# Gated sparse-expert block on eight cores: expert weights loaded, rounded and split in four parts, the last two within the first expert steps; the gate's split moved off VectorE

## The chip, the cores and the metric

The kernel runs on one Trainium2 chip, on 8 cores that do not talk to each other: each core takes 4 of the 32 images. The metric is device time in microseconds, that of the slowest core. The times of the kernel before are 94.26, 93.84 and 93.91 us, median 93.91 us.

## What is computed

The input is x, 32 images of 16x16 pixels with 64 channels. Cut to what matters:

```python
x = x + conv_ref(layernorm_channels(x))          # per image: covariance of a 64 x 256 view, its matrix
                                                 # square root by Newton steps, mean of it -> 64 numbers,
                                                 # two 3x3 convolutions on a 1x1 picture (centre taps),
                                                 # relu, sigmoid; the result scales the image
t = tokens(x)                                    # 1024 tokens of 64 numbers per core
logits = layernorm(t) @ gate_w + gate_b          # 16 experts
dispatch = the two largest shares, renormalised, zero elsewhere
h1, h2 = layernorm(t) @ w1[e], layernorm(t) @ w2[e]          # for all 16 experts e
t = t + sum_e dispatch[:, e] * ((silu(h1) * h2) @ w3[e])
```

Products of tokens with w1, w2 and the gate are made in two terms: a matrix is rounded to a shorter float32 type ("high"), the rest is kept beside it ("low"), and TensorE multiplies with both.

## The kernel before

The 4 images of a core are two pairs (c or q is 0 or 1), 512 tokens each. Five engines run five instruction streams written out in the file, tied together by semaphores only; each engine takes its stream strictly in its written order.

**The opening stages** are named stages (STATS, CENTRE, ..., KEEP_SQUARE0, NEXT_W0, ..., POOLED, ..., LOGITS, ..., WEIGHTS). The table `PLACES` (lines 44 to 57) gives each stage a place for pair 0 and one for pair 1; `stage_order` (line 69) sorts all by place, and every engine walks through that one list and issues the stages that are its own. So the place of a stage says what it stands behind on its engine. The covariance root of a pair is a serial chain that goes around three engines: KEEP_SQUARE on ScalarE (line 361) copies a product out of PSUM, TensorE multiplies (NEXT_W), VectorE forms the next matrix (NEXT_T, line 512), TensorE squares it (SQUARE_T), and ScalarE copies again. KEEP_W_VECTOR (line 517) on VectorE and T_VECTOR on TensorE end the chain, POOLED, CONV1, CONV2, TANH, GATED follow.

**The weights** w1 and w2 (1 MB each in SBUF, since each lies in both halves of the partitions) are fetched by SyncE, in one transfer per half (line 260); small parameters follow on the same queue (lines 263 to 269), then w3. They are rounded in 8 parts of 4 experts, w1 and w2 in turn: ROUND on ScalarE (line 401, waits for the transfer), SPLIT on GpSimd (line 326, waits for its ROUND, adds one to the semaphore `w_split`). The gate's own rounding and split (lines 445 and 447) are two VectorE instructions, placed behind stage KEEP_W1 of pair 1.

**The expert steps**: 16 steps n, 8 per pair, two experts e in each. On TensorE a step is `expand(n)` (8 matmuls of 512 columns, lines 768 and 769) and then `project(n-1)` (line 781). ScalarE does two SiLUs (line 414), VectorE two products (line 585) and `weigh` (line 598), which multiplies by the dispatch weights, and GpSimd adds up (`accumulate`, lines 332 and 335). Ahead of expand(0), (2), (4) and (6) TensorE waits for 2, 4, 6 and 8 SPLITs (line 761). The token stages of pair 1 are done within these steps: the table `LATE` gives each the step after whose main work it is issued, with its engine's order inside the step fixed by the loop: on GpSimd, late stages of step n and then accumulate(n). WEIGHTS of pair 1 is at n = 3 in that table, FIRST at n = 5. `project(n)` needs `weigh` of n-2 or later, and weigh(n) needs the dispatch weights that went through DRAM (lines 274 and 279). `warm` (line 743) are matmuls without a result that are issued ahead of the steps.

Of the kernel before, what the change touches and what calls it, by code (L numbers as in the profile page):

```python
# [23 lines left out]
P = 128  # L24
# [30 lines left out]
          "LOW": (205,), "TOKENS": (212,), "KEEP_TOKENS_LEFT": (218,), "KEEP_TOKENS_RIGHT": (218,), "LOGITS": (224,), "KEEP_LOGITS": (233,),  # L55
          "TOP": (238,), "PLACES": (243,), "SHARE": (248,), "FIRST": (251,), "WEIGHTS": (256,), "ROUND": (43, 72, 77, 82, 89, 96, 107, 118),
          "SPLIT": (50, 79, 96, 108, 120, 132, 145, 157)}

LATE = {"TOKEN_STATS": 0, "TOKEN_AGGREGATE": 0, "TOKEN_INVERSE": 0, "TOKEN_CENTRE": 1, "TOKEN_NORMALISE": 1, "HIGH": 2, "LOW": 2,
        "TOKENS": 3, "KEEP_TOKENS_LEFT": 3, "KEEP_TOKENS_RIGHT": 3, "LOGITS": 4, "KEEP_LOGITS": 4, "TOP": 4, "PLACES": 5, "SHARE": 5,  # L60
        "FIRST": 5, "WEIGHTS": 3}
SPLIT_GATE_AFTER = ("KEEP_W1", 1)

# [11 lines left out]
def build(nc, x, conv_w1, conv_b1, conv_w2, conv_b2, gate_w, gate_b, ffn_w1, ffn_w2, ffn_w3, out):  # L75
# [6 lines left out]
    with ExitStack() as ctx:  # L82
# [89 lines left out]
        x_in = [sem(f"x_in{c}") for c in range(PAIRS)]  # L172
        w1_in, w2_in = [sem(f"w1_in{h}") for h in range(2)], [sem(f"w2_in{h}") for h in range(2)]
        w3_in, gb_in, cb2_in = sem("w3_in"), sem("gb_in"), sem("cb2_in")
# [80 lines left out]
        def _(sp):  # L255
            for c in range(PAIRS):
                sp.dma_start(xs[:, c, :], x_v[:, c, :]).then_inc(x_in[c], 16)
            for raw, w, arrived in ((w1_raw, ffn_w1, w1_in), (w2_raw, ffn_w2, w2_in)):
                for h, part in enumerate(halves):
                    sp.dma_start(raw[part, :, :], w.rearrange("e c h -> c e h")).then_inc(arrived[h], 16)  # L260

            for h, part in enumerate(halves):
                sp.dma_start(cw1[part, :], conv_w1[1, 1, :, :]).then_inc(cw1_in[h], 16)
                sp.dma_start(cb1[part, :], conv_b1.rearrange("(c o) -> c o", o=1)).then_inc(cb1_in[h], 16)
                sp.dma_start(cw2[part, :], conv_w2[1, 1, :, :]).then_inc(cw2_in[h], 16)
            sp.dma_start(cb2[:, :], conv_b2.partition_broadcast(P)).then_inc(cb2_in, 16)
            for h, part in enumerate(halves):
                sp.dma_start(gw[part, :], gate_w).then_inc(gw_in[h], 16)
            sp.dma_start(gb[:, :], gate_b.partition_broadcast(P)).then_inc(gb_in, 16)
            sp.dma_start(w3[:, :, :], ffn_w3.rearrange("e h o -> h e o")).then_inc(w3_in, 16)  # L270
# [16 lines left out]
        def _(pool):  # L287
# [6 lines left out]
            for e in range(E):  # L294
                nc.gpsimd.memset(expert[:, e:e + 1], float(e)).then_inc(consts, 1)

            def stage_of(stage, c):
# [14 lines left out]
                elif stage == "WEIGHTS":  # L312
# [6 lines left out]
                    pool.wait_ge(first_weighed, 2 * (c + 1))  # L319
                    nc.gpsimd.tensor_tensor(dtok[:, c].rearrange("p e j -> p j e"), first[:, c, 0], first[:, c, 1], ALU.add).then_inc(dispatch_made, 1)  # L320
                elif stage == "SPLIT":

                    raw, high, low = ((w1_raw, w1h, w1l), (w2_raw, w2h, w2l))[c % 2]
                    part = parts[c // 2]
                    pool.wait_ge(w_rounded, c + 1)
                    nc.gpsimd.tensor_tensor(low[:, part, :], raw[:, part, :], high[:, part, :].bitcast(F32), ALU.subtract).then_inc(w_split, 1)  # L326
# [12 lines left out]
            for n in range(STEPS - LAST_STEPS):  # L339
                for stage, c in late:  # L340
                    if LATE[stage] == n:
                        stage_of(stage, c)
                accumulate(n)

        @block.scalar
        def _(act):
            def stage_of(stage, c):
# [42 lines left out]
                elif stage == "SHARE":  # L390

                    act.wait_ge(gap_made, c + 1)
                    nc.scalar.activation(share_tanh[:, c, :], gap[:, c, :], ACT.Tanh, scale=0.5).then_inc(share_tanh_made, 1)

                elif stage == "ROUND":

                    raw, high, arrived = ((w1_raw, w1h, w1_in), (w2_raw, w2h, w2_in))[c % 2]
                    part = parts[c // 2]
                    for h in range(2):
                        act.wait_ge(arrived[h], 16)  # L400
                    nc.scalar.activation(high[:, part, :], raw[:, part, :], ACT.Copy).then_inc(w_rounded, 1)  # L401
# [5 lines left out]
            def silu(n):  # L407
                for e in range(2):
# [6 lines left out]
                    if e == 0 and n in AT_DISPATCH:  # L415
                        keep_dispatch(AT_DISPATCH.index(n))

            act.wait_ge(consts, 1)
            nc.scalar.activation(table[:], half[:], ACT.Silu).then_inc(table_loaded, 1)
            for stage, c in order:  # L420
                stage_of(stage, c)
            for n in range(STEPS):
                silu(n)
                for stage, c in late:
                    if LATE[stage] == n:
                        stage_of(stage, c)

        @block.vector
        def _(dve):
# [10 lines left out]
            nc.vector.tensor_scalar(eye15[:], eye[:], 1.5, None, ALU.mult).then_inc(eyes_made, 1)  # L440

            def split_gate():
                for h in range(2):
                    dve.wait_ge(gw_in[h], 16)
                nc.vector.tensor_copy(gw_parts[:, 0, :], gw[:]).then_inc(gw_split, 1)  # L445
                dve.wait_ge(gw_split, 1)
                nc.vector.tensor_tensor(gw_parts[:, 1, :], gw[:], gw_parts[:, 0, :].bitcast(F32), ALU.subtract).then_inc(gw_split, 1)  # L447

# [167 lines left out]
            for stage, c in order:  # L616
                stage_of(stage, c)
                if (stage, c) == SPLIT_GATE_AFTER:
                    split_gate()
            for n in range(STEPS):  # L620
# [236 lines left out]
```

## Time and profile before

| | |
|---|---|
| median of three runs | 93.91 us |
| span of the profiled execution, slowest core (core 0) | 92.2 us |
| spans of the 8 cores | 89.5 to 92.2 us |
| TensorE busy | 76.5 us (83%) |
| VectorE busy | 58.8 us (64%) |
| GpSimd busy | 35.0 us (38%) |
| ScalarE busy | 33.0 us (36%) |

The profile gives one execution's span, from its first to its last instruction; the time of a run also holds what lies around it, 93.91 - 92.2 = 1.7 us by the median. All times below are microseconds from the start of that span. First expert matmul: 33.26. In the tables of the trace PE is TensorE, DVE VectorE, ACT ScalarE, POOL GpSimd, SPq the queue of SyncE, and L768 is line 768.

### The profile page before, as it was taken

The page shows a single profiled execution, that of the slowest core. Times are in us where ns is not written, and L with a number is a line of the kernel's source. Part 1 is how long each engine was busy: PE and PEld are TensorE (multiplying, and loading weights), DVE is VectorE, ACT ScalarE, POOL GpSimd, SP SyncE. Part 2 cuts the span into 40 slices and gives each one's busy share as a digit, 9 for nine tenths or more (in the row PEclk, how much of TensorE's full clock was granted, in tenths as well). Part 3 has the DMA queues.
Part 4 walks back from the last instruction along what each step waited for, and adds up shares of the span by engine and source line. Part 5 has one row for each costly group of instructions (what it writes and reads, how often), then busy time and mean ns, then how long its engine had stood idle before and what let it go on. Part 6 is the DMA issues. An engine that isn't in the chain of part 4 may idle for free.

```text
span 92.2 us, 1364 instructions; the slowest of 8 cores (89.5 to 92.2 us)
## 1 busy us (share of the span) xinstructions
PE 76.5 (83%) x395; PEld 46.7 (51%) x395; DVE 58.8 (64%) x194; ACT 33.0 (36%) x84; POOL 35.0 (38%) x60
## 2 busy tenths in 40 slices
PE   0059456490999999999995999999999999999990
PEld 0016144370985687744561744654475447445480
DVE  5777244159356757887736699558756865677650
ACT  6031153981311505435542235622552253335000
POOL 5145070999905003050003257732911355145000
PEclk9999999999999999999999999999999999999999
DMA  2599991182000000003399920005599920000011
GB/s 48 155 218 212 214 182 29 19 190 40 7 0 0 4 0 0 0 14 114 48 270 209 220 56 7 0 14 81 106 279 199 213 39 0 0 0 0 0 57 57
DMA packets 10135, 7.60 MB, mean 83 GB/s; under 512 B 3344, under 2 KB 8080, under 8 KB 10128
## 3 DMA queue, kind: packets, MB, share of 16 engines
q1 hardware_dynamic: 10128, 7.52, 38.7%
q8 instruction: 3, 0.05, 0.2%
q14 instruction: 4, 0.03, 0.1%
HBM read 7.19 MB, written 0.33 MB: 82 GB/s over the span
## 4 chain that ended last, share of the span: by engine, by line
PE 60%; DMA 19%; SPq 7%; DVE 5%; ACT 3%; issue 2%; ACTq 0%; DVEq 0%
PE bank L768 16%; PE bank L781 14%; PE bank L769 14%; DMA w_raw<-in_L_ffn_w 10%; DMA disp<-dispatch 7%; PE bank L640 5%; PE bank L743 5%; SPq L260 4%; PE bank L801 3%; DMA dispatch<-dT 2%; SPq L279 2%; ACT w1h L401 2%; PE bank L733 1%; DVE gw_parts L447 1%; DVE gw_parts L445 1%
## 5 line engine op out<-in xcount | busy, mean ns | idle before, releaser
L414 ACT ACTIVATE s_buf<-bank 128x512 f32<-128x512 f32 x32 | 19.1, 598 | 27.3 <-PE bank L769 27.3
L585 DVE TENSOR_TENSOR g_buf<-s_buf,bank 128x512 f32<-128x512 f32 x32 | 21.7, 685 | 9.3 <-ACT s_buf L414 8.5
L781 PE MATMUL bank<-g_buf,w 128*64 128x512 f32 x64 | 17.3, 617 | 0.9 <-DVE t_buf L598 0.9
L335 POOL TENSOR_TENSOR acc<-acc,t_buf 128x512 f32<-128x512 f32 x10 | 12.9, 1286 | 13.3 <-DVE t_buf L598 12.9
L768 PE MATMUL bank<-xst,w1h 128*128 128x512 f32 x32 | 15.1, 470 | 0.0
L598 DVE TENSOR_TENSOR t_buf<-bank,disp 128x512 f32<-128x512 f32 x16 | 10.9, 688 | 4.2 <-PE bank L781 1.9
L768 PE MATMUL bank<-xst,w2h 128*128 128x512 f32 x32 | 13.3, 417 | 0.0
L769 PE MATMUL bank<-xst,w1l 128*128 128x512 f32 x32 | 13.3, 416 | 0.0
L769 PE MATMUL bank<-xst,w2l 128*128 128x512 f32 x32 | 13.0, 407 | 0.0
L768 PEld LDWEIGHTS bank<-xst,w1h 128*128 128x128 f32 x32 | 6.4, 200 | 10.0 <-DVE g_buf L585 7.3
L332 POOL TENSOR_TENSOR acc<-t_buf 128x512 f32<-128x512 f32 x2 | 2.6, 1280 | 13.5 <-DVE t_buf L598 13.5
L768 PEld LDWEIGHTS bank<-xst,w2h 128*128 128x128 f32 x32 | 6.4, 201 | 1.6
L769 PEld LDWEIGHTS bank<-xst,w2l 128*128 128x128 f32 x32 | 6.4, 201 | 1.6
L769 PEld LDWEIGHTS bank<-xst,w1l 128*128 128x128 f32 x32 | 6.5, 202 | 0.8
L781 PEld LDWEIGHTS bank<-g_buf,w 128*64 128x64 f32 x64 | 3.2, 134 | 6.5 <-issue 6.1
L649 PE MATMUL bank<-ident,xn 128*128 128x128 f32 x4 | 1.7, 463 | 5.6 <-DVE xn L469 5.5
L326 POOL TENSOR_TENSOR w1l<-w_raw,w1h 128x512 fp32r<-128x512 f32 x4 | 5.1, 1267 | 3.4 <-ACT w1h L401 3.4
L326 POOL TENSOR_TENSOR w2l<-w_raw,w2h 128x512 fp32r<-128x512 f32 x4 | 5.1, 1268 | 2.5 <-ACT w2h L401 2.5
L311 POOL TENSOR_TENSOR rstd<-spread,minus_half 128x2 f32<-128x2 f32 x4 | 2.8, 720 | 5.7 <-DVE spread L460 5.7
L743 PE MATMUL bank<-w1h 128*128 128x512 f32 x9 | 4.9, 679 | 0.0
L512 DVE SCALAR_TENSOR_TENSOR cT<-bank,eye 128x64 f32<-128x64 f32 x6 | 1.3, 225 | 4.7 <-PE bank L640 4.6
L303 POOL TENSOR_TENSOR rstd<-spread,minus_half 128x2 f32<-128x2 f32 x4 | 2.8, 708 | 3.6 <-DVE spread L460 3.6
(118 smaller groups left out, 95.6 us busy)
## 6 DMA issues: line engine op xcount, KB each, us to landing
disp<-dispatch SPq DMA_DIRECT2D x4, 640.0 KB, 10.0
w_raw<-in_L_ffn_w SPq DMA_DIRECT2D x4, 512.0 KB, 9.1
disp<-dispatch SPq DMA_DIRECT2D x4, 256.0 KB, 6.2
w<-in_L_ffn_w SPq DMA_DIRECT2D x1, 512.0 KB, 5.5
disp<-dispatch SPq DMA_DIRECT2D x4, 128.0 KB, 3.6
xs<-in_x SPq DMA_DIRECT2D x2, 128.0 KB, 2.3
out<-o_buf SPq DMA_DIRECT2D x2, 128.0 KB, 1.8
cw<-in_L_conv_w SPq DMA_DIRECT2D x4, 16.0 KB, 4.1
```

Source lines behind the costliest of these rows:

```text
L260: sp.dma_start(raw[part, :, :], w.rearrange("e c h -> c e h")).then_inc(arrived[h], 16)
L303: nc.gpsimd.tensor_tensor(rstd[:, c, own], spread[:, c, own], minus_half[:, own], ALU.pow).then_inc(rstd_made, 1)
L326: nc.gpsimd.tensor_tensor(low[:, part, :], raw[:, part, :], high[:, part, :].bitcast(F32), ALU.subtract).then_inc(w_split, 1)
L335: nc.gpsimd.tensor_tensor(acc[:, q, :], acc[:, q, :], t_buf[:, n % T_BUFS, :], ALU.add).then_inc(accumulated, 1)
L414: nc.scalar.activation(s_buf[:, e, :], ps_h1[e][:, :], ACT.Silu).then_inc(silu_done, 1)
L585: nc.vector.tensor_tensor(g_buf[:, n % 2, e, :], s_buf[:, e, :], ps_h2[e][:, :], ALU.mult).then_inc(hidden_made, 1)
L598: nc.vector.tensor_tensor(t_buf[:, n % T_BUFS, :], ps_y[n % 2][:, :], disp[:, q, k, :], ALU.mult).then_inc(weighed, 1)
L640: last = nc.tensor.matmul(to[image, :], left[image, :], right[image, :], start=start, stop=stop)
L743: nc.tensor.matmul(bank[3][:, 0:W_EXPERTS * HID], w1h[:, 0, :], w1h[:, parts[0], :].rearrange("p e h -> p (e h)"), start=True, stop=True)
L768: nc.tensor.matmul(to[e][:, :], high[:, i, :], xst[:, q, :], start=True, stop=False)
L769: nc.tensor.matmul(to[e][:, :], low[:, i, :], xst[:, q, :], start=False, stop=True).then_inc(made, 1)
L781: last = nc.tensor.matmul(ps_y[n % 2][part, :], w3[:, 2 * (n % EP) + e, :], g_buf[:, n % 2, e, :], start=True, stop=True)
```

## The change

1. SyncE fetches w1 and w2 in four parts of 4 experts: 16 transfers of 128 KB in place of 4 of 512 KB, in the order w1, w2 of part 0, w1, w2 of part 1, then the convolution weights, then parts 2 and 3, then w3.
2. The other small transfers leave SyncE: cb2 and gb are issued by GpSimd behind its first memsets, gw and cb1 (two halves each) by ScalarE ahead of everything.
3. ROUND 0 to 3 and SPLIT 0 to 3 (parts 0 and 1) stay among the opening stages, at other places; ROUND and SPLIT 4, 5, 6, 7 are issued in expert steps n = 0, 1, 2, 3, on ScalarE behind the SiLUs and late stages of the step, on GpSimd behind the late stages of the step and ahead of accumulate(n).
4. The gate's rounding goes to ScalarE and its split to GpSimd, at place 45 of pair 0.

```diff
-          ... "ROUND": (43, 72, 77, 82, 89, 96, 107, 118),
-          "SPLIT": (50, 79, 96, 108, 120, 132, 145, 157)}
+          ... "SPLIT_GATE": (45,), "ROUND": (44, 56, 75, 95), "SPLIT": (59, 67, 80, 100)}
...
-SPLIT_GATE_AFTER = ("KEEP_W1", 1)
+LATE_WEIGHTS = {0: (4,), 1: (5,), 2: (6,), 3: (7,)}
...
-            for raw, w, arrived in ((w1_raw, ffn_w1, w1_in), (w2_raw, ffn_w2, w2_in)):
-                for h, part in enumerate(halves):
-                    sp.dma_start(raw[part, :, :], w.rearrange("e c h -> c e h")).then_inc(arrived[h], 16)
...
+            for i, own in enumerate(parts):
+                for raw, w, arrived in ((w1_raw, ffn_w1, w1_in), (w2_raw, ffn_w2, w2_in)):
+                    for h, part in enumerate(halves):
+                        sp.dma_start(raw[part, own, :], w[own].rearrange("e c h -> c e h")).then_inc(arrived[i][h], 16)
+                if i == 1:
+                    for h, part in enumerate(halves):
+                        sp.dma_start(cw1[part, :], conv_w1[1, 1, :, :]).then_inc(cw1_in[h], 16)
+                        sp.dma_start(cw2[part, :], conv_w2[1, 1, :, :]).then_inc(cw2_in[h], 16)
...
+            pool.dma_start(cb2[:, :], conv_b2.partition_broadcast(P)).then_inc(cb2_in, 16)
+            pool.dma_start(gb[:, :], gate_b.partition_broadcast(P)).then_inc(gb_in, 16)
...
+                elif stage == "SPLIT_GATE":
+                    pool.wait_ge(gw_split, 1)
+                    nc.gpsimd.tensor_tensor(gw_parts[:, 1, :], gw[:], gw_parts[:, 0, :].bitcast(F32), ALU.subtract).then_inc(gw_split, 1)
...
@@ GpSimd, expert steps
                 for stage, c in late:
                     if LATE[stage] == n:
                         stage_of(stage, c)
+                for c in LATE_WEIGHTS.get(n, ()):
+                    stage_of("SPLIT", c)
                 accumulate(n)
...
@@ ScalarE
+                elif stage == "SPLIT_GATE":
+                    for h in range(2):
+                        act.wait_ge(gw_in[h], 16)
+                    nc.scalar.activation(gw_parts[:, 0, :], gw[:], ACT.Copy).then_inc(gw_split, 1)
...
-                        act.wait_ge(arrived[h], 16)
+                        act.wait_ge(arrived[c // 2][h], 16)
...
+            for h, part in enumerate(halves):
+                act.dma_start(gw[part, :], gate_w).then_inc(gw_in[h], 16)
+                act.dma_start(cb1[part, :], conv_b1.rearrange("(c o) -> c o", o=1)).then_inc(cb1_in[h], 16)
...
                 for stage, c in late:
                     if LATE[stage] == n:
                         stage_of(stage, c)
+                for c in LATE_WEIGHTS.get(n, ()):
+                    stage_of("ROUND", c)
...
@@ VectorE
-                if (stage, c) == SPLIT_GATE_AFTER:
-                    split_gate()
```

## Rows read from the trace of the kernel before

**Rows 1.** The page, the chain that ended last: shares of the span by line.

```profile
PE bank L768 16%; PE bank L781 14%; PE bank L769 14%; DMA w_raw<-in_L_ffn_w 10%; DMA disp<-dispatch 7%; PE bank L640 5%; PE bank L743 5%; SPq L260 4%; PE bank L801 3%; DMA dispatch<-dT 2%; SPq L279 2%; ACT w1h L401 2%; PE bank L733 1%; DVE gw_parts L447 1%; DVE gw_parts L445 1%
```

**Rows 2.** Waits, 0 to 34 us: engine and line, releaser, total, times, longest.

```profile
ACT w1h L401 <- DMA w_raw<-in_L_ffn_w: 3.6, 1, 3.6
...
ACT w2h L401 <- DMA w_raw<-in_L_ffn_w: 2.5, 1, 2.5
```

**Rows 3.** Timeline, 8 to 13 us: start, duration, engine, line, operation [idle before].

```profile
8.47 0.29 DVE L469 TENSOR_TENSOR xn<-xn,rstd 128x128 f32<-128x128 f32 x1 [0.29 <-POOL rstd L303]
...
11.10 0.63 ACT L401 ACTIVATE w1h<-w_raw 128x512 fp32r<-128x512 f32 x1 [3.57 <-DMA w_raw<-in_L_ffn_w]
11.64 0.40 ACT L351 ACTIVATE squares<-xn 128x256 f32<-128x256 f32 x1
...
12.62 0.20 ACT L361 ACTIVATE cS<-bank 128x64 f32<-128x64 f32 x1
```

**Rows 4.** Timeline, 14 to 17 us: SQUARE_T1 of pair 0 and the copy behind it.

```profile
14.41 0.48 PE L640 MATMUL bank<-cT 64*64 64x65 f32 x4
...
16.97 0.20 ACT L361 ACTIVATE cS<-bank 128x64 f32<-128x64 f32 x1
```

**Rows 5.** Timeline, 20 to 24 us: the gate's split on VectorE and its neighbours.

```profile
20.32 1.27 POOL L326 TENSOR_TENSOR w1l<-w_raw,w1h 128x512 fp32r<-128x512 f32 x1
...
20.43 1.18 DVE L445 CAST gw_parts<-gw 128x16 fp32r<-128x16 f32 x1
...
20.97 0.22 ACT L361 ACTIVATE cS<-bank 128x64 f32<-128x64 f32 x1 [0.38 <-PE bank L640]
...
21.64 1.19 DVE L447 TENSOR_TENSOR gw_parts<-gw,gw_parts 128x16 fp32r<-128x16 f32 x1
...
22.75 0.14 DVE L517 COPY w_vec<-bank 128x1 f32<-128x1 f32 x1
...
23.05 0.38 PE L640 MATMUL bank<-w_vec,cS 64*64 64x1 f32 x4 [2.12 <-DVE w_vec L517]
```

**Rows 6.** Timeline (SyncE's issues, GpSimd's first power) and transfers: KB each, median landing.

```profile
1.65 6.70 SPq L260 DMA_DIRECT2D w_raw<-in_L_ffn_w  x4
...
4.25 1.40 POOL L303 TENSOR_TENSOR rstd<-spread,minus_half 128x2 f32<-128x2 f32 x2 [2.17 <-DVE spread L460]
...
disp<-dispatch SPq DMA_DIRECT2D x4, 128.0 KB, 3.6
```

**Rows 7.** Timeline, 44 to 50 us: weigh(0), first matmul of expand(4), weigh(1).

```profile
44.28 0.69 DVE L598 TENSOR_TENSOR t_buf<-bank,disp 128x512 f32<-128x512 f32 x1 [0.42 <-issue]
...
46.94 0.47 PE L768 MATMUL bank<-xst,w1h 128*128 128x512 f32 x1
...
49.13 0.69 DVE L598 TENSOR_TENSOR t_buf<-bank,disp 128x512 f32<-128x512 f32 x1 [1.56 <-DMA disp<-dispatch]
```

**Rows 8.** Timeline, 54 to 57 us (expand(6), WEIGHTS of pair 1); a group of the page.

```profile
54.50 0.50 PE L768 MATMUL bank<-xst,w1h 128*128 128x512 f32 x1
...
55.81 0.54 POOL L317 TENSOR_TENSOR first<-first,shares 128x64 f32<-128x64 f32 x2 [1.24 <-DVE shares L576]
...
56.43 0.33 POOL L320 TENSOR_TENSOR dtok<-first 128x64 f32<-128x64 f32 x1
...
L326 POOL TENSOR_TENSOR w2l<-w_raw,w2h 128x512 fp32r<-128x512 f32 x4 | 5.1, 1268 | 2.5 <-ACT w2h L401 2.5
```

**Rows 9.** The chain in order of time, core 0: one 512-column matmul early and one late.

```profile
34.46 0.43 PE bank L768
...
55.46 0.23 PE bank L769
```

**Rows 10.** Stretches: busy by engine, PEclk is granted clock; cores 1 and 3.

```profile
31.90:35.20 3.30, 3.30 (x10) 2.72 (x10) 2.61 (x20) 0.76 (x3) 0.41 (x2) 0.50 0.00 0
...
88.40:90.20 1.80, 0.00 (x0) 0.00 (x0) 0.09 (x1) 0.00 (x0) 0.00 (x0) 1.00 0.21 73
90.30:90.70 0.40, 0.00 (x0) 0.00 (x0) 0.00 (x0) 0.00 (x0) 0.00 (x0) 0.50 0.00 0
```

More of the change, by code:

```diff
@@ L55 @@
           "LOW": (205,), "TOKENS": (212,), "KEEP_TOKENS_LEFT": (218,), "KEEP_TOKENS_RIGHT": (218,), "LOGITS": (224,), "KEEP_LOGITS": (233,),
-          "TOP": (238,), "PLACES": (243,), "SHARE": (248,), "FIRST": (251,), "WEIGHTS": (256,), "ROUND": (43, 72, 77, 82, 89, 96, 107, 118),
-          "SPLIT": (50, 79, 96, 108, 120, 132, 145, 157)}
+          "TOP": (238,), "PLACES": (243,), "SHARE": (248,), "FIRST": (251,), "WEIGHTS": (256,), "SPLIT_GATE": (45,), "ROUND": (44, 56, 75, 95), "SPLIT": (59, 67, 80, 100)}
 LATE = {"TOKEN_STATS": 0, "TOKEN_AGGREGATE": 0, "TOKEN_INVERSE": 0, "TOKEN_CENTRE": 1, "TOKEN_NORMALISE": 1, "HIGH": 2, "LOW": 2,
@@ L172, in build @@
         x_in = [sem(f"x_in{c}") for c in range(PAIRS)]
-        w1_in, w2_in = [sem(f"w1_in{h}") for h in range(2)], [sem(f"w2_in{h}") for h in range(2)]
+        w1_in, w2_in = ([[sem(f"{name}_in{i}_{h}") for h in range(2)] for i in range(W_PARTS)] for name in ("w1", "w2"))
         w3_in, gb_in, cb2_in = sem("w3_in"), sem("gb_in"), sem("cb2_in")
@@ L257, in _ @@
                 sp.dma_start(xs[:, c, :], x_v[:, c, :]).then_inc(x_in[c], 16)
-            for raw, w, arrived in ((w1_raw, ffn_w1, w1_in), (w2_raw, ffn_w2, w2_in)):
-                for h, part in enumerate(halves):
-                    sp.dma_start(raw[part, :, :], w.rearrange("e c h -> c e h")).then_inc(arrived[h], 16)
[L262 to L269, printed above, removed]
+            for i, own in enumerate(parts):
[6 more added lines that the diff above has]
+                        sp.dma_start(cw2[part, :], conv_w2[1, 1, :, :]).then_inc(cw2_in[h], 16)
             sp.dma_start(w3[:, :, :], ffn_w3.rearrange("e h o -> h e o")).then_inc(w3_in, 16)
@@ L440, in _ @@
             nc.vector.tensor_scalar(eye15[:], eye[:], 1.5, None, ALU.mult).then_inc(eyes_made, 1)
[L442 to L447, printed above, removed]
             def row_statistics(c, done):
```

## The prediction

> **What bounds the kernel now.** I read the chain that ended last first, then the waits of the opening, then the timeline around each line that the change touches, and the granted clock last. The chain by line [rows 1] has two regimes. In the expert steps it is TensorE: lines 768, 769 and 781 hold 44% of the span, and from 50 us on nothing else appears in it but the tail. Ahead of the first expert matmul (33.26) it runs through the fetch of w1 and w2 (10% plus 4% for issuing), the ROUNDs of ScalarE and the gate's split on VectorE. So a microsecond taken from the opening is a microsecond of the end, unless the steps get a wait of their own, and a wait of TensorE in the steps is paid in full.
>
> The waits show where the opening stands still: ScalarE waits 3.6 us for w1 and 2.5 us for w2 [rows 2]. It is needed in every turn of the root's chain, and it is in-order.
>
> **Part by part, the opening.** (a) Before, ROUND 0 waits until 11.10, and SQUARES of pair 1 stands behind it at 11.64 although its input was there at 8.47 + 0.29 = 8.76; KEEP_SQUARE0 of pair 0 comes 0.98 us behind SQUARES, at 12.62 [rows 3]. With parts, ROUND 0 is done ahead of 8.8, SQUARES starts at 8.80, and ROUND 1, new between the two, adds 0.54 (the spacing 11.64 - 11.10): KEEP_SQUARE0 at 8.80 + 0.98 + 0.54 = 10.32. Gain 2.3 us, for both pairs, since the copies of pair 1 stand ahead of it.
>
> (b) SQUARE_T1 of pair 0 ends at 14.41 + 0.48 = 14.89, its copy runs at 16.97 [rows 4], because ROUND 1 (waiting for w2), 2 and 3 are ahead. After, only ROUND 2 is ahead, and there is over a microsecond for its 0.6. Gain 16.97 - 14.95 = 2.0 us.
>
> (c) The two gate instructions on VectorE last 1.18 and 1.19 us for 16 columns [rows 5]. Each ends when a GpSimd split ends (20.32 + 1.27 = 21.59): the two engines can't be in SBUF together there. KEEP_W_VECTOR stands behind them and runs at 22.75, and TensorE has idled 2.12 us for it; NEXT_W2 of pair 1, whose input was kept at 20.97 + 0.22 = 21.19, is queued behind that. Gain 2.0 us on pair 1, the later pair. The new forms (a ScalarE copy of 16 columns, bounded by the 0.14 to 0.20 us of its smallest and its 64-column copies, and a GpSimd subtract, at most the 0.33 us of the 64-column add [rows 8]) lie at 8.2 to 8.7 us, where ROUND 0 and SPLIT 0 leave room.
>
> Sum 6.3 us. I take off 0.3: SPLITs now run from 8.7 to 13 us beside NORMALISE, ROW_TERMS and KEEP of pair 1, and rows 5 show that a VectorE instruction on SBUF data alone may then wait for a split. **Opening: 6.0 us, bounds 4.5 and 6.5.**
>
> Does the data arrive? The four old issues took 6.70 us for 2 MB [rows 6], so a 128 KB transfer costs some 0.42 us of issue if it goes by bytes; the first two of them took 0.7 each, which I take. A 128 KB transfer lands 3.6 us from issue. Second halves are issued at 2.35 (w1 part 0), 3.7, 5.0 and 6.3 us and land by 6.0, 7.3, 8.6 and 9.9; ROUND 0 to 3 want them at 7.5, 9.2, 10.6 and 13.5. Covered by 1.5 us or more. ScalarE's four issues (2.4 us at the 0.6 us that SyncE pays) and its table load (1.28 us) end at 4.6, its first work was at 6.01.
>
> GpSimd's two issues have no row. Lower bound nothing: GpSimd idles 2.17 us ahead of its first power at 4.25 [rows 6]. The nearest rows are SyncE's issues of 0.6 us, two of them fit. Upper bound, at SyncE's slowest (2.4 us each, when its queue was full): 4.8 - 2.2 = 2.6 us late for everything. I take 0; the bounds of the opening hold 1.5 of it.
>
> Here a rule speaks against the change. The Trainium skill, DMA: Bandwidth & Descriptors, SWDGE vs HWDGE vs iDMA, says that GpSimd builds the descriptors of its transfers in software, into SBUF, and can be shut out there by VectorE; the same page's specifications give about 1 us for such a transfer's first byte against 0.6. By 1 us each the two issues would fill 2.0 of the 2.17 us, and the sum would not move. No row here shows it.
>
> **The steps.** ROUND 4 to 7 on ScalarE (0.61 us each) fall into pauses of 0.8 us or more behind the second SiLU; ROUND 7 pushes a SiLU by 0.3 us, while VectorE waits for the dispatch weights until 49.13 anyway [rows 7]. Nothing. With the times of before: SPLIT 4 runs at 40.4, may hold back NORMALISE of pair 1 by up to 1.3 us, and that is swallowed by the same wait (1.56 us). SPLIT 5 stands behind accumulate(0), that is behind weigh(0), which ends at 44.97, and ends at 46.25; expand(4) wants it at 46.94 [rows 7]. Just in time. If it were late by up to a microsecond, the 1.1 us that TensorE idles ahead of 49.97 would cover it.
>
> SPLIT 7 is the expensive one. GpSimd issues it in step 3 behind the late stage WEIGHTS of pair 1. That stage waits for VectorE's FIRST of step 5 and runs from 55.81 to 56.43 + 0.33 = 56.76 [rows 8]. So SPLIT 7, ready to run since 48 us, ends at 56.8 + 1.27 = 58.1. TensorE wants all eight splits ahead of expand(6), which began at 54.50. Queued behind that wait are project(5), the transpose of the dispatch weights of pair 1 and all the rest. **Stall 58.1 - 54.5 = 3.6 us**, bounds 3.4 and 4.0, and nothing behind gives it back, since TensorE has no pause after 51 us.
>
> **The clock.** TensorE idles longer here than anywhere in its steps. At the end of the run core 3 fell to 0.50 of the clock (1.2 GHz) between 90.2 and 90.3, 2 us after its last matmul; and core 1 was at 0.50 for 31.90 to 35.20 after a thin stretch, while its matmuls were dense [rows 10]. A 512-column matmul takes 0.43 us at the low level and 0.23 at the high [rows 9]. If the clock falls in or just behind the stall and stays down as long as it did on core 1, 3.3 us of dense work: 3.3 x (1 - 0.23/0.43) = 1.5 us. Bounds: 0 (the fall does not come) and twice that less what lies in the pause, 2.6. I take 1.5, since core 1's is the nearest stretch.
>
> Sum for the profiled execution: 92.2 - 6.0 + 3.6 + 1.5 = 91.3 us of span, and with the 1.7 us around it **93.0 us**.
>
> **Rivals.**
> *The clock holds.* Core 0 had 1.00 for the 3 us behind its last work. Then 93.0 - 1.5 = 91.5 us. Against it: on the five cores whose span reaches far enough the fall came within 3 us. 0.15.
>
> *Issue time per transfer, not per byte (slower).* If each of the 16 weight issues costs what each of the 4 did, 6.70/4 = 1.68 us, part 1 of w1 is issued by 11.7 and lands near 13.7, and part 1 of w2 by 15.1 and near 17. ROUND 2 then holds KEEP_SQUARE1 up to 14.3 (for 12.6) and ROUND 3 holds KEEP_SQUARE2 until 17.7 (for 14.5). The opening gains 6.0 - 3.2 = 2.8 us and the time is 96.2. It decides from about 1.0 us per issue. Against it: the first two took 0.7 each; the longer ones came when the queue was full of bytes. 0.12, with a GpSimd that is late by its upper bound (95.6) in it 0.17.
>
> *No stall.* If GpSimd's WEIGHTS did not stand ahead of SPLIT 7, 93.9 - 6.0 = 87.9 us. The written order speaks plainly against it. 0.04.
>
> **How the numbers follow.** The forecast has 0.64, with its own range 92.2 to 94.1 (opening 5.5 to 6.3, stall 3.5 to 3.8, clock 1.2 to 2.2). A measurement of this kernel can tell about 0.5% from no change, that is 0.47 us: faster is below 93.44. Of the 0.64, 0.44 lies below, 0.15 within, 0.05 above. Faster 0.44 + 0.15 + 0.04 = 0.63, same 0.15, slower 0.05 + 0.17 = 0.22. The range 91.4 to 95.3 takes in the second case and part of the slow one, and leaves the last out.
>
> **What would show it.** First expert matmul at 27.2 (33.26 before). No wait of ScalarE on w_raw above 0.3 us. KEEP_W_VECTOR of pair 0 at once behind its matmul. One idle piece of TensorE of 3.6 us ahead of expand(6), released by GpSimd line 326 behind WEIGHTS, at about 48.5 us. Behind it matmuls of 0.43 us for some 3 us and a granted clock of 0.50. I am wrong if ScalarE still waits for weights, if the first power on GpSimd comes later than 4.3, or if TensorE doesn't stand ahead of expand(6).

## The result, and the profile after

The changed kernel takes 96.18 us, median of 4 runs (95.05 to 96.6), beside 93.88 us for the kernel before on the same chip (4 runs, 93.51 to 94.26). The ratio is 1.0175, with the 95% interval 1.0097 to 1.0254: slower, by 1.0 to 2.5%. That ratio is smaller than that of the medians, 1.0245, because it goes by the fast runs alone (95.05 and 95.88 us after), and the other two lie over 1.5% above the fastest and count as slow. The forecast was 93.0 us, faster; the range ended at 95.3.

The profiled execution of the kernel after lasts 94.7 us on its slowest core, core 4, 2.5 us more than the 92.2 of before. In the line numbers of after, 770 and 771 are the expand matmuls (768 and 769 before), 783 is project, 407 is ROUND, 326 is SPLIT, 400 and 320 are the gate's rounding and split.

First the parts of the page that answer to rows 1: the chain that ended last by line, two rows of its queues, and the row of the weights' transfers (KB each, median us from issue to landing).

```profile
span 94.7 us, 1376 instructions; the slowest of 8 cores (90.5 to 94.7 us)
...
q1 hardware_dynamic: 9712, 7.47, 36.2%
q0 software_dynamic: 64, 0.04, 4.2%
...
PE bank L783 12%; PE bank L770 12%; PE bank L771 10%; PE bank L803 2%; POOL w2l L326 1%; DVE o_buf L617 1%; PE bank L792 1%; POOL first L314 1%; POOL dtok L317 0%; PE bank L755 0%; DVE shares L580 0%; POOLq L334 0%
...
w_raw<-in_L_ffn_w SPq DMA_DIRECT2D x16, 128.0 KB, 3.8
```

GpSimd's line 326 stands in the chain now: TensorE waits for a split. And the new queue of GpSimd (q0) moved 0.04 MB in 64 packets that took 4.2% of sixteen engines' span, that is 0.042 x 16 x 94.7 = 64 us of engine time, 1.0 us for each packet. The queue that brings the weights used 36.2% for 7.47 MB.

The waits of core 4 between 0 and 34 us (engine and line, releaser: total, times, longest), which answer to rows 2:

```profile
ACT w1h L407 <- DMA w_raw<-in_L_ffn_w: 4.8, 1, 4.8
POOL gw_parts L320 <- ACT gw_parts L400: 4.7, 1, 4.7
```

The timeline of the opening, same core (start, duration, engine, line, operation, idle before and its releaser), answers to rows 3, 5 and 6:

```profile
1.65 8.55 SPq L260 DMA_DIRECT2D w_raw<-in_L_ffn_w  x8
2.16 0.73 POOL L291 DMA_DIRECT2D cb<-in_L_conv_b  x1
2.89 0.54 POOL L292 DMA_DIRECT2D gb<-in_L_ffn_gate_b  x1
4.20 1.41 POOL L300 TENSOR_TENSOR rstd<-spread,minus_half 128x2 f32<-128x2 f32 x2 [0.78 <-DVE spread L464]
...
12.25 0.63 ACT L407 ACTIVATE w1h<-w_raw 128x512 fp32r<-128x512 f32 x1 [4.76 <-DMA w_raw<-in_L_ffn_w]
...
13.06 0.22 POOL L320 TENSOR_TENSOR gw_parts<-gw,gw_parts 128x16 fp32r<-128x16 f32 x1 [4.67 <-ACT gw_parts L400]
13.29 0.61 ACT L407 ACTIVATE w2h<-w_raw 128x512 fp32r<-128x512 f32 x1
14.39 0.20 ACT L363 ACTIVATE cS<-bank 128x64 f32<-128x64 f32 x1
...
20.12 0.16 DVE L521 COPY w_vec<-bank 128x1 f32<-128x1 f32 x1
```

ROUND 0 needs a quarter of the bytes that it needed before and runs at 12.25, later than the 11.10 of [rows 3]. (On the eight cores it runs at 9.22 to 12.25.) The first copy of the root's chain, KEEP_SQUARE0, comes at 14.39 instead of 12.62, and the gate's split on GpSimd, which waits for ScalarE's rounding, stands idle for 4.7 us on the way. GpSimd spent 0.73 and 0.54 us on issuing its two transfers and started its first power at 4.20, no later than before [rows 6]. SyncE's first eight issues of weights stretched over 8.55 us, where the whole 2 MB took 6.70 before [rows 6]. What is gained comes afterwards: KEEP_W_VECTOR runs at 20.12, with no gate instruction of VectorE ahead of it.

The expert steps, same core, answer to rows 7 and 8:

```profile
30.89 0.77 PE L770 MATMUL bank<-xst,w1h 128*128 128x512 f32 x1
...
45.70 0.62 ACT L407 ACTIVATE w2h<-w_raw 128x512 fp32r<-128x512 f32 x1
...
52.94 0.23 DVE L580 TENSOR_SCALAR shares<-share_tanh 128x4 f32<-128x4 f32 x2
53.25 0.54 POOL L314 TENSOR_TENSOR first<-first,shares 128x64 f32<-128x64 f32 x2 [1.24 <-DVE shares L580]
53.87 0.32 POOL L317 TENSOR_TENSOR dtok<-first 128x64 f32<-128x64 f32 x1
54.15 1.26 POOL L326 TENSOR_TENSOR w2l<-w_raw,w2h 128x512 fp32r<-128x512 f32 x1
55.46 0.50 PE L770 MATMUL bank<-xst,w1h 128*128 128x512 f32 x1 [3.45 <-POOL w2l L326]
```

And stretches of core 4 (from:to, length, busy time and count on PE, PEld, DVE, ACT and POOL, then granted clock, DMA share, GB/s):

```profile
4.00:9.00 5.00, 3.45 (x20) 2.03 (x20) 3.96 (x21) 2.09 (x7) 2.78 (x4) 1.00 0.92 44
52.00:55.40 3.40, 0.01 (x1) 0.00 (x0) 1.73 (x14) 0.20 (x1) 2.09 (x6) 1.00 0.01 2
55.50:56.60 1.10, 1.10 (x5) 0.89 (x6) 0.00 (x0) 0.38 (x1) 1.10 (x1) 0.93 0.00 0
56.70:60.10 3.40, 3.40 (x10) 1.13 (x8) 1.97 (x3) 0.72 (x2) 0.19 (x1) 0.54 0.01 2
60.20:91.00 30.80, 30.80 (x132) 16.85 (x132) 20.37 (x31) 11.02 (x19) 11.32 (x9) 1.00 0.36 74
```

The stall is there, 3.45 us: ROUND 7 is done at 46.3, but GpSimd takes WEIGHTS of pair 1 first, which waits for VectorE's shares of 52.94 to 53.17, and SPLIT 7 runs at 54.15 (rows of lines 314, 317 and 326). Behind it the clock falls to near its lower level, 1.2 GHz: 10 matmuls in 3.4 us, where the later stretch has 132 in 30.8.

The first of these stretches names the surprise. From 4 to 9 us the DMA engines of core 4 were busy for 0.92 of the time and moved 44 GB/s; in the kernel before the same stretch moved 205 to 218 GB/s on all cores, in the kernel after 41 to 106. The queues in that stretch, core 4 (packets, MB, share of the sixteen engines):

```profile
q0 software_dynamic: 46, 0.04, 76.0%
q1 hardware_dynamic: 359, 0.18, 15.5%
```

Of the 0.92, GpSimd's queue holds 0.76 and the queue with the weights 0.155.

So the 2.5 us of the profiled execution divide like this, slowest core against slowest core. The first expert matmul comes at 30.89 instead of 33.26: -2.4. From there to where expand(6) could have started, 55.46 - 3.45 - 30.89 = 21.1, is as before (54.50 - 33.26 = 21.2). The stall is +3.45. From expand(6) to the end it is 94.7 - 55.46 = 39.2 instead of 92.2 - 54.50 = 37.7: +1.5, the clock. Sum -2.4 - 0.1 + 3.45 + 1.5 = 2.5. Only the first term is far from the forecast, which had -6.0.

### The profile page after: what moved, and what is told of

It reads as the page before. It is cut to its first block and busy times, and to the rows that moved or that the text cites. A ratio compares the mean times of both kernels' runs of the same rounds, so it can differ in the third digit from the quotient of the medians.

```text
span 94.7 us, 1376 instructions; the slowest of 8 cores (90.5 to 94.7 us)
## 1 busy us (share of the span) xinstructions
PE 78.0 (82%) x395; PEld 47.2 (50%) x395; DVE 57.7 (61%) x192; ACT 33.3 (35%) x85; POOL 36.5 (39%) x63
## 3 DMA queue, kind: packets, MB, share of 16 engines
q1 hardware_dynamic: 9712, 7.47, 36.2%
## 5 line engine op out<-in xcount | busy, mean ns | idle before, releaser
L783 PE MATMUL bank<-g_buf,w 128*64 128x512 f32 x64 | 18.0, 641 | 0.6 <-DVE t_buf L602 0.6
L308 POOL TENSOR_TENSOR rstd<-spread,minus_half 128x2 f32<-128x2 f32 x4 | 2.8, 720 | 9.0 <-DVE spread L464 9.0
L665 PE MATMUL bank<-xT 128*64 128x64 f32 x16 | 1.4, 328 | 4.0 <-ACT xT L356 4.0
L407 ACT ACTIVATE w1h<-w_raw 128x512 fp32r<-128x512 f32 x4 | 2.5, 620 | 4.8 <-DMA w_raw<-in_L_ffn_w 4.8
```

The source lines that it names most:

```text
L308: nc.gpsimd.tensor_tensor(rstd[:, c, own], spread[:, c, own], minus_half[:, own], ALU.pow).then_inc(token_rstd_made, 1)
L783: last = nc.tensor.matmul(ps_y[n % 2][part, :], w3[:, 2 * (n % EP) + e, :], g_buf[:, n % 2, e, :], start=True, stop=True)
```

## Experiments

Three theories are weighed, the first two from the start and the third from experiment 7 on. **A**: transfers issued by GpSimd take long per packet and clog the DMA engines for the weights; the two must go back to SyncE. **B**: it is the number of issues or the early transfers of ScalarE. **C**: it is the content of the two transfers, one row of DRAM spread over 128 partitions (`partition_broadcast`), whichever queue issues it early: call it the spread. The stall and the clock are tested beside them. Each ratio is to the kernel before on the same chip, with its 95% interval. Diffs are against the kernel after, unless another is named. Every variant computes all of the block.

**1. The two transfers back on SyncE.**

```diff
@@ SyncE, behind cw1 and cw2
+                    sp.dma_start(cb2[:, :], conv_b2.partition_broadcast(P)).then_inc(cb2_in, 16)
+                    sp.dma_start(gb[:, :], gate_b.partition_broadcast(P)).then_inc(gb_in, 16)
@@ GpSimd
-            pool.dma_start(cb2[:, :], conv_b2.partition_broadcast(P)).then_inc(cb2_in, 16)
-            pool.dma_start(gb[:, :], gate_b.partition_broadcast(P)).then_inc(gb_in, 16)
```

> The changed kernel with cb2 and gb issued by SyncE behind the convolution weights, none by GpSimd. Theory A (the two GpSimd transfers hold the 16 DMA engines and so delay the weights): part 0 of w1 lands by about 6 us, ScalarE doesn't wait for it, the first expert matmul comes at about 27.2 on every core (28.3 to 30.9 in the changed kernel), and the time falls by 2.5 to 3.5 us from 96.2 to about 93.2. Theory B (16 small transfers cost issue time each, or those on ScalarE's queue are in the way): part 0 still lands at 9 to 12 us, the time stays at 95.5 to 96.5.

Measured: 92.82 us (92.16 to 93.42) beside 94.01, ratio 0.9898 (0.98 to 0.9995). The timeline of its slowest core:

```profile
1.65 5.31 SPq L260 DMA_DIRECT2D w_raw<-in_L_ffn_w  x8
...
7.59 0.61 ACT L407 ACTIVATE w1h<-w_raw 128x512 fp32r<-128x512 f32 x1
...
9.34 0.61 ACT L407 ACTIVATE w2h<-w_raw 128x512 fp32r<-128x512 f32 x1
...
10.45 0.23 ACT L363 ACTIVATE cS<-bank 128x64 f32<-128x64 f32 x1
...
26.97 0.77 PE L770 MATMUL bank<-xst,w1h 128*128 128x512 f32 x1
...
52.37 0.79 PE L770 MATMUL bank<-xst,w1h 128*128 128x512 f32 x1 [3.45 <-POOL w2l L326]
```

Neither ROUND waits; both run where the prediction wanted them (7.5 and 9.2), KEEP_SQUARE0 is at 10.45 (10.32 predicted), and the first expert matmul of the eight cores is at 26.2 to 27.0 (27.2 predicted). The eight weight issues take 5.31 us, 0.66 each. Moving two transfers of 40 KB together is worth 96.18 - 92.82 = 3.4 us (2.7 if the kernel after is put at the 95.47 between its two lower runs; experiments 2 and 3, which differ by the same edit, give 90.64 - 87.19 = 3.45). The 16 weight issues and ScalarE's four transfers are all still there, so neither alone does the harm: B falls here, and A or C is left.

**2. SPLIT 7 in step 2, ahead of WEIGHTS.**

```diff
+LATE_SPLITS = {0: (4,), 1: (5,), 2: (6, 7)}
@@ GpSimd
-                for c in LATE_WEIGHTS.get(n, ()):
+                for c in LATE_SPLITS.get(n, ()):
```

> The changed kernel with SPLIT 7 issued by GpSimd in step 2, behind SPLIT 6 and so ahead of WEIGHTS of pair 1; nothing else. Theory (the stall ahead of expand(6) is the wait for SPLIT 7, and the low clock behind it comes of the stall): TensorE's 3.5 us idle piece is gone, the granted clock stays at 1.00 there, time 96.2 - 3.5 - 1.5 = 91.2. Rival (the clock would have fallen anyway, or the wait is taken over by a next one, say accumulate held up by two splits in a row): 92.7 or more.

Measured: 90.64 us (90.0 to 91.23) beside 94.01, ratio 0.9671 (0.9576 to 0.9765). On the slowest core SPLIT 7 is done at 50.26 and expand(6) starts without an idle piece:

```profile
48.96 1.30 POOL L327 TENSOR_TENSOR w2l<-w_raw,w2h 128x512 fp32r<-128x512 f32 x1
...
51.08 0.50 PE L771 MATMUL bank<-xst,w1h 128*128 128x512 f32 x1
```

No core stalls there, and the mean granted clock is 0.98 to 1.00. The stall with its clock is worth 96.18 - 90.64 = 5.5 us (4.8 from 95.47; experiments 1 and 3, which differ by the same edit, give 92.82 - 87.19 = 5.6); 3.45 of that is the idle time.

**3. Both edits.**

> Both edits of e1_small_on_sync and e2_split7_early. If they are independent: 96.2 - 3 - 5 = 88.2 us, first expert matmul at 27.2, no idle of TensorE ahead of expand(6). If the shorter opening brings a new wait (weights of parts 2 and 3 or the dispatch weights late), above 89.5.

Measured: 87.19 us (87.12 to 87.76) beside 94.01, ratio 0.9328 (0.9255 to 0.9401): faster than both kernels by over 6%. Its spans are 83.7 to 85.4 us, and the gains of 1 and 2 add up from the median of all runs: 96.18 - 3.36 - 5.54 = 87.28 (from 95.47 the same sum gives 87.99, 0.8 above the measured time).

**4. The kernel before, with only cb2 and gb moved to GpSimd** (the GpSimd lines of the change, none of the rest).

> The kernel before with one edit: cb2 and gb issued by GpSimd behind its memsets in place of SyncE. Theory A: the 64 packets of GpSimd's queue take about 60 us of DMA engine time here too, w1 lands 2 to 4 us later than 11.1 and the time rises from 93.9 to 95.5 to 97.5. Theory B: no change, 93.5 to 94.3.

Measured: 96.65 us (96.43 to 97.81) beside 94.01, ratio 1.035 (1.0241 to 1.0459). ROUND 0 on the slowest core:

```profile
13.96 0.63 ACT L401 ACTIVATE w1h<-w_raw 128x512 fp32r<-128x512 f32 x1 [6.49 <-DMA w_raw<-in_L_ffn_w]
```

On the eight cores it runs at 11.98 to 14.93, for 11.10 in [rows 3]. The 64 packets take 2.2% of sixteen engines' span of 94.9 us, 33 us or 0.5 us each, half of what was expected and half of what they take in the kernel after. The harm needs nothing else of the change.

**5. ScalarE's four transfers (gw, cb1) on SyncE behind the convolution weights, GpSimd's two as in after.**

```diff
@@ SyncE, behind cw1 and cw2
+                        sp.dma_start(gw[part, :], gate_w).then_inc(gw_in[h], 16)
+                        sp.dma_start(cb1[part, :], conv_b1.rearrange("(c o) -> c o", o=1)).then_inc(cb1_in[h], 16)
@@ ScalarE
-                act.dma_start(gw[part, :], gate_w).then_inc(gw_in[h], 16)
-                act.dma_start(cb1[part, :], conv_b1.rearrange("(c o) -> c o", o=1)).then_inc(cb1_in[h], 16)
```

> The changed kernel with gw and cb1 issued by SyncE behind the convolution weights in place of ScalarE; cb2 and gb stay on GpSimd. Theory A (only the GpSimd transfers matter): no gain, 95.5 to 97 us, first expert matmul at 28 to 31 as in the changed kernel; the gate's rounding may wait some more since gw lands at 13 or later. Theory B2 (ScalarE's four small transfers are in the way of the weights): the time falls to 93 to 94.5.

Measured: 98.75 us (97.96 to 99.03) beside 94.32, ratio 1.0473 (1.0394 to 1.0553). Slower still: SyncE issues gw only at 8.7 to 11.9 us, and the gate's rounding, at place 45, waits for it on ScalarE with the chain's copies behind. That confounds the size, which is above the 97 us that was expected. ROUND 0 still waits for w1 for 1.7 to 2.0 us on six of the eight cores (0.3 us and nothing on two), less than the 1.7 to 4.8 us in the kernel after, and the stretch of 4 to 9 us has 45 to 154 GB/s. So the weights are held up without ScalarE's four transfers too; whether these add to it is not shown.

**6. The stall kept, but filled.** Experiment 1, and ahead of the wait for SPLIT 7 thirteen 512-column matmuls without a result, into the bank that the warm-up matmuls use.

```diff
+                    if n == 6 and e == 0:
+                        pe.wait_ge(logits_kept, PAIRS)
+                        for _ in range(13):
+                            nc.tensor.matmul(bank[7][:, :], w1h[:, 0, :], w1h[:, parts[0], :].rearrange("p e h -> p (e h)"), start=True, stop=True)
                     if q == 0 and i % W_EXPERTS == 0:
                         pe.wait_ge(w_split, 2 * (i // W_EXPERTS + 1))
```

> e1_small_on_sync with 13 matmuls of 512 columns without a result put ahead of TensorE's wait for SPLIT 7, into an unused bank: some 3.0 us of work in a stall of 3.5. If the low clock behind the stall comes of TensorE's idling: the granted clock stays 1.00 behind it and the time falls by what the low clock costs, 1.2 to 2.0 us from 92.8, to about 91.3; the stall itself stays. Rival (the clock falls for another reason, or the fall costs nothing): 92.5 to 93.1.

Measured: 90.63 us (90.01 to 91.85) beside 94.32, ratio 0.9603 (0.9519 to 0.9687). The timeline of its slowest core, and a stretch of core 2 behind the wait in experiment 1 and here:

```profile
48.81 3.24 PE L765 MATMUL bank<-w1h 128*128 128x512 f32 x13
52.37 0.50 PE L774 MATMUL bank<-xst,w1h 128*128 128x512 f32 x1 [0.33 <-POOL w2l L326]
```

```profile
53.00:56.00 3.00, 3.00 (x8) 0.94 (x6) 1.82 (x3) 0.60 (x1) 0.07 (x1) 0.50 0.01 3
```

```profile
53.00:58.00 5.00, 5.00 (x23) 2.76 (x20) 3.03 (x5) 2.00 (x4) 1.99 (x2) 1.00 0.03 7
```

On the slowest core of each, expand(6) starts at the same 52.37 as in experiment 1, but it runs at the full clock. From expand(6) to the end the eight cores take 37.6 to 37.8 us here, as the 37.7 before. In experiment 1 they take 37.7 to 40.4, 39.3 on average; in the kernel after all eight take 39.2 to 39.4. So the clock costs 1.5 us in the kernel after, and between 0 (core 5) and 2.7 us (core 2) in experiment 1; by the medians, where the slowest core counts, it is 92.82 - 90.63 = 2.2 us, and by the two ratios to the kernel before, (0.9898 - 0.9603) x 94 = 2.8 us.

**7. The two transfers on ScalarE's queue, behind its own four.**

```diff
@@ ScalarE, ahead of everything
+            act.dma_start(cb2[:, :], conv_b2.partition_broadcast(P)).then_inc(cb2_in, 16)
+            act.dma_start(gb[:, :], gate_b.partition_broadcast(P)).then_inc(gb_in, 16)
```

> The changed kernel with cb2 and gb issued by ScalarE at the very start, behind its own four. Theory A (it is GpSimd's way of issuing that clogs, not the transfers as such or their early time): as e1_small_on_sync, first expert matmul at 26.2 to 27.0, 92.2 to 93.4 us; ScalarE's table load ends at 5.8, just ahead of its first work at 6.0. Rival (transfers that spread one row to 128 partitions at the start are bad wherever they are issued): 95 us or more.

Measured: 96.42 us (95.22 to 96.69) beside 94.32, ratio 1.0163 (1.0045 to 1.0281). The timeline of ScalarE, the queues and landings of the first 16 us, and the stretch of 4 to 9 us, core 6:

```profile
7.46 0.61 ACT L405 ACTIVATE w1h<-w_raw 128x512 fp32r<-128x512 f32 x1
...
11.65 0.63 ACT L405 ACTIVATE w2h<-w_raw 128x512 fp32r<-128x512 f32 x1 [2.31 <-DMA w_raw<-in_L_ffn_w]
```

```profile
q10 hardware_dynamic: 608, 0.05, 2.5%
...
cb<-in_L_conv_b ACTq DMA_DIRECT2D x1, 32.0 KB, 7.5
gb<-in_L_ffn_gate_b ACTq DMA_DIRECT2D x1, 8.0 KB, 7.8
```

```profile
4.00:9.00 5.00, 3.19 (x20) 2.01 (x20) 3.94 (x21) 3.60 (x10) 3.31 (x6) 1.00 0.51 101
```

Theory A falls: without any transfer on GpSimd's queue the time is that of the kernel after. w1 arrives in time, issued before the two; part 0 of w2, issued beside them, comes late (ROUND 1 at 10.42 to 12.88 on the eight cores). What differs is how it looks. Here the two transfers hardly use the engines (2.5% for the whole queue), and the DMA engines are busy for only 0.34 to 0.56 of the stretch, and yet they move no more than 85 to 137 GB/s, where they moved 182 to 203 in experiment 1.

**8. gb alone on GpSimd, later.** Experiment 3, with gb issued by GpSimd behind SPLIT 3.

> e3_both with gb alone issued by GpSimd, behind SPLIT 3, at about 15 us, when the weights of parts 2 and 3 and w3 are under way and nobody waits for them before 33 us. Theory A: its packets still hold the DMA engines for about 1 us each, but the time stays within 0.5 of e3_both (87.2), since nothing waits for a transfer there. Rival (GpSimd transfers cost in themselves, by the descriptors or by VectorE's port): 88 or more.

Measured: 87.41 us (87.16 to 87.97) beside 94.32, ratio 0.9291 (0.9222 to 0.9361). No harm. Its 32 packets take 0.7% of the span of 85.4 us: 0.007 x 16 x 85.4 / 32 = 0.3 us each.

**9 and 10. Other content, same time and same queues.** Experiment 1, with the two halves of cw1 (64 different rows of 256 bytes each) issued at the start: by GpSimd (9), by ScalarE behind its four (10).

```diff
@@ experiment 9, GpSimd, where cb2 and gb were
+            for h, part in enumerate(halves):
+                pool.dma_start(cw1[part, :], conv_w1[1, 1, :, :]).then_inc(cw1_in[h], 16)
@@ experiment 10, ScalarE, ahead of the table load
+            for h, part in enumerate(halves):
+                act.dma_start(cw1[part, :], conv_w1[1, 1, :, :]).then_inc(cw1_in[h], 16)
```

> e1_small_on_sync with the two halves of cw1 (64 rows of 256 B each, all different; as many rows and bytes as cb2) issued by GpSimd at its start; cb2 and gb stay on SyncE. Theory S (it is the spreading of one row of DRAM to 128 partitions that holds up all transfers): no harm, w2 part 0 ready at 9.2 us, first expert matmul at 26.2 to 27.0, 92.3 to 93.4 us. Theory G (it is GpSimd's issuing): as the changed kernel, ScalarE waits 1.7 us or more for part 0, 95 to 96.5.

> e1_small_on_sync with the two halves of cw1 issued by ScalarE at its start, behind its four; the counterpart of e7_small_on_scalar with different rows in place of one row spread. Theory S: no harm, 92.3 to 93.4 us. Rival (any further early transfer in 128 short rows holds up the weights, also in hardware queues): w2 part 0 at 10.4 us or later as in e7_small_on_scalar, 95 or more.

Measured: 92.3 us (91.89 to 93.05), ratio 0.9833 (0.9791 to 0.9875), and 92.79 us (91.73 to 93.68), ratio 0.9851 (0.9736 to 0.9967), both beside 93.9. Both are at experiment 1's 92.82 or a little under it. The queues in the first 16 us of experiment 9:

```profile
q1 hardware_dynamic: 4657, 2.23, 56.9%
q10 hardware_dynamic: 320, 0.01, 1.2%
q0 software_dynamic: 64, 0.03, 1.0%
```

GpSimd's queue has again 64 packets and nearly the same bytes, and they take 0.010 x 16 x 16 = 2.6 us of engine time instead of 64 us: 0.04 us each. The first expert matmul is at 26.2 to 27.0 on both. So neither the queue nor the early moment does harm by itself; it takes the spread, early and beside the weights. Issued by SyncE at 9.57 and 10.20 us in experiment 1, the same two spreads landed after 4.9 and 4.5 us, and no harm is seen. C holds for the two transfers together. One difference is left: the rows of cw1 are as long as the pieces of cb2 (256 bytes), but the pieces of gb have 64 bytes, and no experiment has different rows as short as that or one of the two spreads alone at the start.

**11. The gate's split back on VectorE,** as in the kernel before, in experiment 3.

> e3_both with the gate's rounding and split back on VectorE behind KEEP_W1 of pair 1, as before. If its 2.4 us came of GpSimd's splits holding SBUF: in e3_both the last opening split ends at about 15.5 us and the gate's instructions run at about 14.5 to 16.5, so they cost 0.3 to 1.5 us: 87.5 to 88.7. If VectorE needs 1.2 us each for them in any case: 2.0 us, 89.2.

Measured: 89.15 us (88.49 to 89.44) beside 93.9, ratio 0.949 (0.9421 to 0.9559). The timeline of its slowest core, and of that of experiment 3 below it:

```profile
8.46 1.26 POOL L328 TENSOR_TENSOR w1l<-w_raw,w1h 128x512 fp32r<-128x512 f32 x1
8.53 1.34 DVE L482 TENSOR_TENSOR xn<-xn,rstd 128x128 f32<-128x128 f32 x1 [0.29 <-POOL rstd L302]
...
17.13 0.17 DVE L458 CAST gw_parts<-gw 128x16 fp32r<-128x16 f32 x1
17.33 0.18 DVE L460 TENSOR_TENSOR gw_parts<-gw,gw_parts 128x16 fp32r<-128x16 f32 x1
```

```profile
8.37 0.29 DVE L474 TENSOR_TENSOR xn<-xn,rstd 128x128 f32<-128x128 f32 x1 [0.29 <-POOL rstd L301]
...
8.48 1.32 POOL L327 TENSOR_TENSOR w1l<-w_raw,w1h 128x512 fp32r<-128x512 f32 x1
```

The same two instructions that took 1.18 and 1.19 us in [rows 5] take 0.17 and 0.18 with no split of GpSimd beside them. Still the edit costs 89.15 - 87.19 = 1.96 us. The two instructions themselves are not what it pays for. With the gate's subtract gone from GpSimd, SPLIT 0 starts 0.07 us ahead of VectorE's second NORMALISE of pair 1 instead of 0.11 us behind it, and that instruction takes 1.34 us where it took 0.29, on all eight cores. KEEP_SQUARE0 comes at 11.42 on the slowest core (10.22 in experiment 3) and the last copy of the chain at 19.28 (18.07): the 1.2 us are lost before the gate's instructions run, and these add nothing to it. The first expert matmul comes at 27.2 to 28.0 (26.2 to 27.0), 1.0 us later by the means. The rest lies in the steps, on the slowest core mostly in one idle piece of TensorE of 1.45 us at 51.97, which waits for `weigh`; why `weigh` was late is not shown.

**12. The weights whole,** w1 and w2 in four transfers of 512 KB, in experiment 3.

> e3_both with w1 and w2 fetched in whole halves (4 transfers of 512 KB) as before, everything else as in e3_both. If the parts are what frees the opening: ScalarE waits for w1 until about 11 and for w2 until about 15.3 us, KEEP_SQUARE0 of pair 0 comes 5.9 us later, first expert matmul at 32.5, time 93. If the arrival of part 0 alone would do and the rest is slack: under 90.

Measured: 93.61 us (92.86 to 94.7, 10 runs) beside 93.9, ratio 0.9993 (0.9946 to 1.004). ScalarE on its slowest core:

```profile
11.25 0.63 ACT L408 ACTIVATE w1h<-w_raw 128x512 fp32r<-128x512 f32 x1 [3.71 <-DMA w_raw<-in_L_ffn_w]
...
15.82 0.63 ACT L408 ACTIVATE w2h<-w_raw 128x512 fp32r<-128x512 f32 x1 [3.43 <-DMA w_raw<-in_L_ffn_w]
```

The waits of [rows 2] are back, the first expert matmul is at 32.2 to 33.4, and the whole gain of experiment 3 is gone: 93.61 - 87.19 = 6.4 us. The parts free the opening, as terms (a) and (b) say. The 6.4 us are what they are worth in the new order of stages, though: here ROUND 1, at place 56, stands ahead of KEEP_SQUARE0 and holds it back to 16.93 us with its wait, where in the kernel before ROUND 1 stood behind it, and it ran at 12.62.

## Why the prediction was wrong

**The step that failed** is the one on GpSimd's two issues. The text says "I take 0" and bounds them by how late they could make GpSimd's own work. GpSimd was not late (4.20 us). What was not in the sum at all is what the two transfers do to others on the way: the paragraph "Does the data arrive?" counted issue and landing of the weights as if they were alone and called them "covered by 1.5 us or more". With the spread in flight ROUND 0 waited up to 4.8 us. The missing term is 96.18 - 92.82 = 3.4 us, more than the 1.5 us that the bounds of the opening held for GpSimd, and it turns the sign. I had listed the right symptom ("No wait of ScalarE on w_raw above 0.3 us", "I am wrong if ScalarE still waits for weights"), but no rival had this cause. The same paragraph took 3.6 us from issue to landing from the transfers of the dispatch weights; without the spreads (experiment 1) those of w_raw took 4.4 us by the median, which its 1.5 us of slack still covered.

**The opening otherwise.** Without the two transfers it gained more than the 6.0 us: slowest core against slowest core 33.26 - 26.97 = 6.3, by all cores' means 6.4. A single step agrees: KEEP_SQUARE0 at 10.45 for 10.32. The division into terms is not confirmed. (a) and (b) had 4.3 us, and whole weights in the new order cost 6.4 us (experiment 12). For (c), the mechanism held: 1.18 us becomes 0.17 when no split runs beside it. Its 2.0 us was not measured by itself. The 1.96 us of experiment 11 are near it by luck, since they come of a clash of SPLIT 0 with NORMALISE and not of the gate's instructions; that clash is what the prediction took off 0.3 us for.

The Trainium skill, SBUF — State Buffer, section "SBUF: two separate sides", says that GpSimd and VectorE share a port pair as an exclusive lock which the one that comes first holds for its whole instruction, where VectorE's instruction has two inputs in SBUF or runs in one of its fast modes. The 1.18 us that end with GpSimd's split, against 0.17 us away from it, agree, and so do the 1.34 us behind SPLIT 0 in experiment 11.

**The stall** was sized at 3.6 us and measured 3.45 on every core, at the place, with the releaser and for the reason given; 48.5 us was named for its start, and in experiment 1, where the opening is as forecast, it starts at 52.37 - 3.45 = 48.9.

**The clock** fell, as the likeliest case had it: 1.5 us were taken and 1.5 us measured on the eight cores of the profiled kernel after, 1.6 on average in experiment 1; there the slowest core of many makes 2.2 us by the medians, inside the bounds of 0 and 2.6, and 2.8 us by the ratios, just outside. That experiment 1 comes so near to the 93.0 us is in part luck: from its first expert matmul to the stall its slowest core needs 21.95 us where the sum had 21.2, and the eight cores need 19.4 to 22.0, a spread that the sum left out.

**The rivals.** "Issue time per transfer" gave 96.2 us, nearly the measured time, and is false all the same: eight issues take 5.31 us in experiment 1, 0.66 each, where it needed 1.68. The 8.55 us for the same eight in the profile after are the queue backing up behind clogged engines, an effect and not the cause. "The clock holds" and "no stall" did not happen. A forecast by that rival would have been near in time with the wrong remedy (fewer transfers, which cost 6.4 us in experiment 12).

**The rule that was weighed.** The prediction cited the Trainium skill, DMA: Bandwidth & Descriptors, section "SWDGE vs HWDGE vs iDMA", on GpSimd's building descriptors in software and VectorE shutting it out. Issuing took 0.73 and 0.54 us of GpSimd here, less than the 1 us tried with it (the page's 1 us is the time to the first byte, which no run here shows), and experiments 7 and 9 show that the queue was not the cause. The Trainium skill, SBUF — State Buffer, section "SBUF: two separate sides", advises moving a transfer that VectorE holds up in this way to ScalarE's or SyncE's queue, where it runs at full speed beside VectorE. That remedy did not help here: on ScalarE's queue (experiment 7) the two landed 7.5 and 7.8 us from their issue and the kernel took 96.42 us. By this the cause was another, and the measurement decides.

**What stays open.** Which property of the spread does the harm, the one DRAM row that all engines of all cores read or the many small pieces per destination, was not separated, nor cb2 from gb; nor why its packets are long on GpSimd's queue (1.0 us) and the engines partly idle on ScalarE's. Nor was it shown whether ScalarE's four transfers make it worse. Nor was the spread tried with a copy of its own for each core.

## What to carry to other kernels

A transfer has two costs: what its issuer pays, and what it does to every transfer in flight beside it; look for the second whenever a small parameter is moved ahead of or beside weights that an engine is waiting for, and above all when it spreads one row over all partitions. Put such a transfer behind the last weights that are needed early: it cost nothing there, and 3.4 us in front. When work is moved into an in-order engine's later steps, look up what it stands behind: the input of SPLIT 7 was ready 7.8 us before it ran. One step earlier in GpSimd's order, ahead of WEIGHTS, it ran 4.3 us sooner behind the first expert matmul (19.0 us for 23.3), and that was worth 5.5 us. And where VectorE and GpSimd both work on SBUF data, look at which of them starts first: in experiment 11 SPLIT 0 came 0.07 us ahead of a VectorE instruction instead of 0.11 us behind it, and that instruction took 1.05 us longer.

## What the runs showed of the hardware that I had not expected

- Two spreads of 32 KB and 8 KB, early on all eight cores, brought what the DMA engines move from 182 to 203 GB/s per core (experiment 1) down to 41 to 106 (kernel after) and 85 to 137 (on ScalarE's queue) between 4 and 9 us.
- On GpSimd's queue 64 packets took 1.0 us each with the spreads in the kernel after, 0.5 us in experiment 4, and 0.04 us each with different rows. The spread itself landed 5.4 and 8.7 us from issue there, and w_raw 5.0 by the median of the first 16 us.
- The engines can be 0.92 busy at 44 GB/s or 0.51 busy at 101 GB/s under the same harm, so the DMA share alone does not tell it. The Trainium skill, DMA: Bandwidth & Descriptors, section "Queues, rings and completion order", says that a DMA engine takes turns between its queues and finishes a whole packet before it switches. The first pair of numbers agrees: 64 us of long packets on sixteen engines is 4 us of each. Why the second pair comes out as it does stays open.
- The same pause of TensorE, 3.45 us, cost one core nothing and another 2.7 us of clock in one execution (experiment 1), and filling it with work that nobody reads took all of that away.
